# A perceiver layer on one core: the feed-forward's second half spills into the next pass, taps move to VectorE, quantising takes two steps

**Trace summary.** One profiled execution on the slowest core, in us unless ns is written; L12 is line 12 of the kernel. 1 busy time (PEld: TensorE's weight loads), 2 busy tenths in 40 slices (PEclk: granted clock), 3 DMA queues, 4 the chain that ended last, 5 costly groups with the idle time before them and its releaser, 6 DMA issues.

```text
span 1315.2 us, 23724 instructions
## 1 busy us (share of the span) xinstructions
PE 1098.9 (84%) x8772; PEld 582.2 (44%) x8772; DVE 1031.7 (78%) x1892; ACT 934.6 (71%) x1970; POOL 597.2 (45%) x314
## 2 busy tenths in 40 slices
PE   6798999999889889789888989889889889862653
PEld 3354555555444445345444445445444334441221
DVE  7787987776689996867689997866689998715975
ACT  4486777877889986656979986756988886734422
POOL 5121046711369996101259997101269993002630
PEclk9898999999999999979999999979999999975996
DMA  4677665554546564335446654435347552011210
GB/s 130 98 141 151 102 104 86 100 100 93 92 83 132 129 120 88 56 63 113 74 81 132 124 116 100 72 59 108 66 81 121 88 96 43 1 58 21 72 36 8
DMA packets 67523, 116.36 MB, mean 88 GB/s; under 512 B 18128, under 2 KB 44624, under 8 KB 60848
## 3 DMA queue, kind: packets, MB, share of 16 engines
q1 hardware_dynamic: 67408, 114.85, 45.7%
HBM read 60.12 MB, written 1.18 MB: 47 GB/s over the span
## 4 chain that ended last, share of the span: by engine, by line
PE 54%; DVE 19%; ACT 11%; issue 7%; POOL 5%; DMA 3%; SPq 1%; DVEq 0%; POOLq 0%
PE ps_o L724 13%; PE ps_s L711 13%; PE ps_m L699 11%; DVE mx L1229 5%; ACT prob L922 3%; PE misc L746 3%; PE misc L760 3%; DVE hs L1434 2%; PE misc L774 2%; PE misc L807 2%; POOL xc L1189 2%; DVE wbuf L1434 2%; POOL hs L1182 1%; PE misc L829 1%; DMA bc<-bc_scratch 1%
## 5 line engine op out<-in xcount | busy, mean ns | idle before, releaser
L1229 DVE TENSOR_REDUCE mx<-ps_m 128x1 f32<-128x512 f32 x1024 | 655.6, 683 | 178.6 <-PE ps_m L699 176.2
L922 ACT ACTIVATE prob<-ps_s 128x512 f32<-128x512 f32 x1024 | 565.3, 600 | 227.1 <-PE ps_s L711 222.5
L711 PE MATMUL ps_s<-qp,kp 98*128 98x256 bf16 x2048 | 402.6, 279 | 33.0 <-ACT prob L922 32.4
L699 PE MATMUL ps_m<-kp,qp 96*128 96x512 bf16 x1024 | 388.5, 389 | 20.0 <-DVE mx L1229 12.8
L711 PEld LDWEIGHTS ps_s<-qp,kp 98*128 98x128 bf16 x2048 | 169.8, 99 | 293.4 <-ACT prob L922 175.6
L724 PE MATMUL ps_o<-prob,v_all 128*17 128x256 f32 x4096 | 280.6, 393 | 0.7 <-ACT prob L922 0.7
L1146 POOL TENSOR_TENSOR kpart<-krest,kpart 128x512 bf16<-128x512 f32 x55 | 64.2, 1166 | 188.9 <-ACT kpart L963 184.8
L1139 POOL TENSOR_TENSOR krest<-krest,kpart 128x512 f32<-128x512 f32 x28 | 32.4, 1156 | 247.6 <-ACT kpart L945 247.6
L724 PEld LDWEIGHTS ps_o<-prob,v_all 128*17 128x17 f32 x4096 | 95.6, 98 | 110.2 <-issue 58.7
L1104 POOL TENSOR_TENSOR xbuf<-u_s,bc 128x1024 f32<-128x1024 f32 x32 | 78.7, 2458 | 126.5 <-DVE u_s L1408 108.9
L699 PEld LDWEIGHTS ps_m<-kp,qp 96*128 96x128 bf16 x1024 | 101.7, 100 | 73.7 <-DVE mx L1229 37.5
(11 more groups left out here) (225 smaller groups left out, 1234.9 us busy)
## 6 DMA issues: line engine op xcount, KB each, us to landing
kp<-kpart SPq DMA_DIRECT2D x378, 128.0 KB, 3.3
ctx_c<-in_ctxT SPq DMA_DIRECT2D x109, 256.0 KB, 3.3
bc<-bc_scratch SPq DMA_DIRECT2D x128, 128.0 KB, 3.6
qp<-qpart SPq DMA_DIRECT2D x384, 8.0 KB, 3.2
wbuf<-in_winT SPq DMA_DIRECT2D x4, 1024.0 KB, 8.0
x_next<-in_x SPq DMA_DIRECT2D x8, 256.0 KB, 3.7
wbuf<-in_woutT SPq DMA_DIRECT2D x3, 512.0 KB, 6.2
wbuf<-in_wgT SPq DMA_DIRECT2D x2, 512.0 KB, 4.4
```

The costliest lines, as they stand in the source:

```text
L699: mm(ps_m[:, U % 3, :], qp[0:SROWS, slot, t * P:(t + 1) * P], kp[0:SROWS, slot, c * 512:(c + 1) * 512], start=True, stop=True).then_inc(s_ ...
L711: last = mm(ps_s[:, i % 2, j * NQ:(j + 1) * NQ], kp[0:MROWS, slot, k * P:(k + 1) * P], qp[0:MROWS, slot, :], start=True, stop=True)
L922: f(prob[:, T % 3, half * 512:(half + 1) * 512], ps_s[:, i % 2, :], ACT.Exp).then_inc(s_exp, 1)
L1229: v.tensor_reduce(mx[:, head % 2, t, c:c + 1], ps_m[:, U % 3, :], AX_X, ALU.max).then_inc(s_red, 1)
```

**Timings so far.**

| | before |
|---|---|
| median of 3 runs | 1317.72 us (1315.36 to 1317.85) |
| profiled execution, its own time | 1316.96 us |
| its span | 1315.2 us |
| PE busy | 1098.9 us (84%) |
| DVE (VectorE) busy | 1031.7 us (78%) |
| ACT (ScalarE) busy | 934.6 us (71%) |
| POOL (GpSimd) busy | 597.2 us (45%) |
| chain that ended last | PE 54%, DVE 19%, ACT 11%, issue 7%, POOL 5% |
| mean granted TensorE clock | 0.941 |

**Computes.**

```
x = x + xattn(layernorm(x), ctx)            # 16 heads of 16, 4096 keys
x = x + mamba(layernorm(x))                 # in_proj, conv of 4 taps + bias, silu, scan of 16 states, gate, out_proj
x = x + ffn(layernorm(x))

act_quant(x): scale = 127 / max(max|x| over the row, 1e-5)
              q = clip(round(x * scale), -128, 127) / scale
ffn(x): g = act_quant(x) @ ternary(w_gate).T;  u = act_quant(x) @ ternary(w_up).T
        h = relu(g)**2 * u                   # 1024 wide
        return act_quant(h) @ ternary(w_down).T
```

**Modification.** The feed-forward gets buffers for each row tile (in tiles that are free by then), its gate is squared in place, and in passes 1 and 2 its end moves to entries (16, s), which become steps of head 0 of the next pass; the last batch's keeps its places. The result `x2` moves to the space of `bc`. ScalarE makes only tap 0 of the convolution; VectorE adds taps 1 to 3 in 12 multiply-adds of 256 columns per batch. The quantiser takes the lower clip away and joins the upper one with the last step.

```
+FFN_LAST = (((13, 7), (14, 1), (14, 2), (14, 3), (14, 2), (14, 4), (14, 4), (14, 5), (14, 6), (15, 1), (15, 3)),
+            ((14, 5), (14, 6), (14, 7), (15, 2), (14, 7), (15, 3), (15, 3), (15, 4), (15, 5), (15, 5), (15, 7)))
+FFN_AT = (((13, 7), (14, 1), (14, 2), (14, 3), (14, 2), (14, 5), (14, 6), (14, 7), (15, 0), (15, 3), (15, 5)),
+          ((14, 5), (14, 7), (15, 1), (15, 2), (15, 1), (15, 4), (15, 5), (15, 6), (15, 7), (16, 2), (16, 4)))
...
-        at = iter([(1, 5), (1, 6), (1, 6), (1, 7), (2, 0), (2, 1), (2, 2), (2, 3)])
-        for tap in range(4):
+        job(1, 5, "tap", 0)
+        job(1, 6, "tap", 1)
+        at = iter([(1, 6), (1, 7), (2, 0), (2, 1), (2, 2), (2, 3)])
+        for tap in range(1, 4):
             for half in range(2):
-                job(*next(at), "tap", tap, half)
+                job(*next(at), "conv", tap, half)
...
-        for t, at in enumerate((((13, 7), (14, 1), (14, 2), (14, 3), (14, 2), (14, 4), (14, 4), (14, 5), (14, 6), (15, 1), (15, 3)),
-                                ((14, 5), (14, 6), (14, 7), (15, 2), (14, 7), (15, 3), (15, 3), (15, 4), (15, 5), (15, 5), (15, 7)))):
+        for t, at in enumerate(FFN_LAST if b == B - 1 else FFN_AT):
...
+def _with_spilled(kind):
+    tables = [_timetable(b)[kind] for b in range(B)]
+    merged = []
+    for b in range(B):
+        table = {at: list(uses) for at, uses in tables[b].items() if at[0] < NH}
+        for (h, s), uses in (tables[b - 1].items() if b else ()):
+            if h >= NH:
+                table[h - NH, s] = list(uses) + table.get((h - NH, s), [])
+        merged.append(table)
+    return merged
...
-        x2 = xm
+        x2 = bc[:, 0, :, :]
-        f_hq = d_b[:, 0:FI]
-        f_hT = d_b[:, FI:2 * FI].rearrange("p (a b) -> p a b", a=FT)
-        f_relu = flat(hs)
-        f_sq = flat(dA)
-        f_h = flat(dBu)
+        f_hq = [d_b[:, t * FI:(t + 1) * FI] for t in range(QT)]
+        f_hT = [flat(xc).bitcast(BF16)[:, t * FI:(t + 1) * FI] for t in range(QT)]
+        f_h = (flat(dBu), flat(zs))
...
                 if kind == "tap":                      # ScalarE
-                    tap, half = what[1:]
...
-                    dst = (xc, delta, u_s, delta)[tap]
+                    half = what[1]
                     for e in (2 * half, 2 * half + 1):
-                        last = f(dst[:, e, :], xpad[:, e, tap:tap + NQ], ACT.Identity, scale=cw_s[:, e, tap:tap + 1],
-                                 bias=cb_s[:, e:e + 1] if tap == 0 else 0.0)
+                        last = f(xc[:, e, :], xpad[:, e, 0:NQ], ACT.Identity, scale=cw_s[:, e, 0:1], bias=cb_s[:, e:e + 1])
...
-                if kind == "tap" and what[1] and what[2]:     # GpSimd
...
-                    g.tensor_tensor(flat(xc), flat(xc), flat(src), ALU.add).then_inc(s_conv, 1)
...
             def quantise(src, dst, scale):             # VectorE
                 link(v.tensor_scalar(src, src, scale, ROUND, ALU.mult, ALU.add))
-                link(v.tensor_scalar(src, src, ROUND - 128.0, ROUND + 127.0, ALU.max, ALU.min))
-                return v.tensor_scalar(dst, src, -ROUND, None, ALU.add)
+                return v.tensor_scalar(dst, src, ROUND + 127.0, -ROUND, ALU.min, ALU.add)
...
+                if kind == "conv":
+                    tap, half = what[1:]
...
+                    for e in (2 * half, 2 * half + 1):
+                        last = v.scalar_tensor_tensor(xc[:, e, :], xpad[:, e, tap:tap + NQ], cw_s[:, e, tap:tap + 1],
+                                                      xc[:, e, :], ALU.mult, ALU.add)
+                    last.then_inc(s_conv, 1)
...
                 if kind == "up":
-                    if t:
-                        dve.wait_ge(s_hq, nth_mix(b, 2 * QT, 2 * t + c - 1))
...
                 if kind == "quantise_h":
-                    if t and c == 0:
-                        full_wait(dve, b, ("hT", t - 1))
```

More of the change, by code:

```diff
@@ L78, in bank @@
     def bank(h, s, *use):
-        banks.setdefault((h, s), []).append(use)
+        banks.setdefault((h, s), []).append((b, use))
     def job(h, s, *what):
-        jobs.setdefault((h, s), []).append(what)
+        jobs.setdefault((h, s), []).append((b, what))
     def mixer():
@@ L210, in has_v @@
     return b < B - 1 or not v_unit(h)[2]
-TABLES = [_timetable(b) for b in range(B)]
-BANKS = [t[0] for t in TABLES]
-JOBS = [t[1] for t in TABLES]
+def _with_spilled(kind):
[8 more added lines that the diff above has]
+    return merged
+BANKS, JOBS = _with_spilled(0), _with_spilled(1)
 MIXER = ("wo", "in", "xproj", "dt", "mixout", "xqT", "gate", "up", "hT", "down")
-MIXER_JOBS = ("o_norm", "tap", "silu", "softplus_nabs", "softplus_exp", "softplus_u", "softplus_ln",
+MIXER_JOBS = ("o_norm", "tap", "conv", "silu", "softplus_nabs", "softplus_exp", "softplus_u", "softplus_ln",
               "softplus_sum", "start_y", "decay", "state", "gate_y", "x_scale", "quantise_x", "h_max",
@@ L227, in _order @@
 def _order(table, keep=lambda what: True):
-    return [what for h in range(NH) for s in range(STEPS) for what in table.get((h, s), ()) if keep(what)]
+    return [what for h in range(NH) for s in range(STEPS) for bb, what in table.get((h, s), ()) if bb == B - 1 and keep(what)]
 USES_FIRST = [("K", 0), ("K", 1), ("xnT", "att"), ("K", 2), ("q", 0), ("K", 3), ("q", 1)]
@@ L239 @@
     for _s in range(STEPS):
-        LAST += [_w for _w in beside(B - 1, _h, _s) if _w[0] in MIXER + MIXER_JOBS or "mix" in _w or "ffn" in _w or "out" in _w]
+        LAST += [_w for _bb, _w in beside(B - 1, _h, _s)
+                 if _bb == B - 1 and (_w[0] in MIXER + MIXER_JOBS or "mix" in _w or "ffn" in _w or "out" in _w)]
 def units_at(T):
@@ L260, in has_sums @@
     return head > 0 and (head - 1) % NH > 0
-ALL_BANKS = [(SETUP, 0, _u) for _u in BANKS_FIRST]
+ALL_BANKS = [(SETUP, 0, (SETUP, _u)) for _u in BANKS_FIRST]
 for _b in range(B):
@@ L266 @@
         ALL_BANKS += [(_b, _T, _u) for _u in BANKS[_b].get((_T // STEPS, _T % STEPS), [])]
-ALL_BANKS += [(AFTER, 0, _u) for _u in LAST_BANKS]
+ALL_BANKS += [(AFTER, 0, (AFTER, _u)) for _u in LAST_BANKS]
 NTH_USE, _used, _last = {}, [0, 0], 0
@@ L277 @@
     _used[_last] += 1
-    NTH_USE[_b, _u] = (_last, _used[_last])
+    NTH_USE[_u] = (_last, _used[_last])
 def nth(b, per, n, first=0):
@@ L493, in fill_wait @@
                 eng.wait_ge(s_xfree[k], n - 1)
-            if SPARE_BEHIND.get(b) == use:
+            if SPARE_BEHIND.get(b) == (b, use):
                 eng.wait_ge(s_scan, nth_mix(b, 2 * NS, 2 * NS))
@@ L550, in mixer_side @@
                         sp.wait_ge(s_tern, 1)
+                    else:
+                        free_wait(sp, b - 1, ("mixout", QT - 1))
                     sp.dma_start(win_s, winT).then_inc(s_win, 16)
@@ L564, in mixer_side @@
                     sp.wait_ge(s_bcw, nth_mix(b, 16, 16))
+                    if b > 1:
+                        sp.wait_ge(s_out, (b - 1) * 16)
                     load_bc(0)
@@ L644, in _ @@
                             load_head(ahead, [s - 1])
-                        for what in beside(b, h, s):
+                        for bb, what in beside(b, h, s):
                             if what[0] in ("K", "V"):
@@ L652, in _ @@
                                     load_ctx(b + 1 if later or h + 1 == NH else b, what[0], c)
-                            if b:
-                                mixer_side(b, what, out[b - 1:b])
+                            if bb:
+                                mixer_side(bb, what, out[bb - 1:bb])
                         if b < B - 1 and (h, s) == (0, 7):
@@ L848, in fill @@
                     for i in range(FT):
-                        last = nc.tensor.transpose(px_b[:, i * P:(i + 1) * P], f_hq[:, i * P:(i + 1) * P], id_b[:, :])
+                        last = nc.tensor.transpose(px_b[:, i * P:(i + 1) * P], f_hq[use[1]][:, i * P:(i + 1) * P], id_b[:, :])
                 if kind == "down":
@@ L853, in fill @@
                     for i in range(FT):
-                        last = mm(ps_x[:, 0:D], f_hT[:, i, :], wd_q[:, i, :], start=(i == 0), stop=(i == FT - 1))
+                        last = mm(ps_x[:, 0:D], f_hT[use[1]][:, i * P:(i + 1) * P], wd_q[:, i, :], start=(i == 0), stop=(i == FT - 1))
                 last.then_inc(s_xfull[k], 1)
@@ L889, in _ @@
                                 pass1(U)
-                        for use in BANKS[b].get((h, s), []):
-                            fill(b, use)
+                        for bb, use in BANKS[b].get((h, s), []):
+                            fill(bb, use)
                         if s % 2 == 0:
@@ L1006, in work @@
                 if kind == "tap":
-                    tap, half = what[1:]
[L1008 to L1011, removed]
-                    dst = (xc, delta, u_s, delta)[tap]
+                    half = what[1]
+                    free_wait(act, b, ("in", half))
                     for e in (2 * half, 2 * half + 1):
```

(56 more changed lines are left out.)

**Predicted.** Attention was taken as paced by TensorE (84% busy). Gains of about 14 us (feed-forward), 6 (taps) and 5 (tail) made 25 us, less some 5 for a next limit: 1297 us, between 1286 and 1309.

**After the run.** The kernel now needs 3.1% less time.

| | before | after |
|---|---|---|
| median | 1317.78 us (1315.36 to 1324.64, 4 runs) | 1279.64 us (1275.3 to 1283.33, 4 runs) |
| ratio after / before | | 0.969, 95% interval 0.9656 to 0.9724 |
| profiled execution, its own time; span | 1316.96; 1315.2 us | 1275.3; 1273.5 us |
| mean granted TensorE clock | 0.941 | 0.949 |

A forecast was written before the change was run, and what follows sets the result against it.

The forecast's parts named there:

- The end of the feed-forward: Feed-forward's end, two passes: TensorE waits of 4.1 and 2.4 us and 3 us of half clock mostly won, about 14 us.
- The two-step quantising: Tail: six clips go, four of 0.43 us and two of about 0.3, for 2.3 us.
- The taps: Convolution taps move from ScalarE to VectorE: 2 us in each of three passes, 6 us, plus 2.9 us in the tail.
- The 5 us taken off for a new limit: Whole kernel: some 5 us off the 25 us gain, because a lifted stall is often partly replaced by the next limit.
- The slower end: VectorE's taps delay the maxima and spilled transposes delay next head 0, outweighing gains: 1322 us; slower by over 0.2%, chance 0.04.

**Why the prediction was right in direction and too small.**

The kernel went from 1317.8 to 1279.6 us. The main causes are two, and they add: the feed-forward's new places in the timetable, worth 16 to 18 us (with the old places alone put back the kernel took 1297.5 us), and quantising in two steps instead of three, worth 12 to 14 us (with the clip alone put back it took 1293.3; with both put back 1309.2). 1297 us, between 1286 and 1309, was forecast. Of the 18 us by which the forecast gain of 20 us fell short of the measured 38, the clips in the passes are some 9 to 11 and the places some 7 to 9, while the taps gave some 5 less than forecast.

- **The end of the feed-forward: right in mechanism, too small in size.** The forecast read two waits of TensorE, 4.1 us before the last transposes and 2.4 us for a bank, added 3 us for the half clock behind them, and took 14 us for two passes, less 5 us for a new limit, so about 9; the places measured 15.9 and 17.9, net of what they cost elsewhere. With the old places and the three steps both waits stand in the trace as before (4.1 and 2.8 us). Moving only the last transposes and the product behind them into the next pass took the kernel from 1297.5 to 1286.3 us, so that one wait with its half clock makes up most of it. Before the change the clock was 0.50, the lower of its two levels (1.2 GHz), for 10.2 us from inside this wait on; after it the granted clock of heads 13 to 15 of that pass is 1.00. The Trainium skill, "PSUM — Partial Sum Buffer", section "Engine vs sequencer instructions", says that matmuls start and complete in program order; the trace agrees: behind the transposes that waited 4.1 us, ScalarE's next exponential stood 5.2 us for its scores.
- **The two-step quantising: the step that failed.** The forecast counted the clips only in the tail, "where nothing hides anything", for 2.3 us; their time in the passes it put at nothing, without a reason. With the clip alone put back the kernel took 13.7 us more (11.7 at the old places), and the tail is only 2.0 us of it (3.0).
  - At the old places the traces account for it. There the quantising is the chain that TensorE waits for: the waits in the third pass were 4.1 and 2.8 us with the clip and 3.2 and 1.5 without, and the granted clock of heads 14 and 15 was 0.92 and 0.80 against 1.00 and 0.85. The two heads were 4.7 us longer in each of the second and third pass (46.7 against 41.9 us in the third). With the tail that is 12.4 of the 12.8 us between the two profiled executions.
  - At the new places it is accounted for in part. The two profiled executions lie 16.5 us apart. Head 15 is 2.3 us longer in each of the second and third pass: VectorE is 96% busy there (17.98 of 18.80 us), the clip (0.43 us) and a last step that took 1.28 us instead of 0.43 beside an addition of GpSimd delay the reductions of the maxima, and TensorE stands 1.9 us for a score bank. Head 15 of the fourth pass is 0.9 us longer. Another 8.6 us lie in head 13 of three passes; in the third its waits for the maxima were 1.8 us with the clip and without, but the granted clock was 0.76 against 1.00. Why the clock fell there in the one execution and not in the other stays open.
  - The Trainium skill, "VectorE: DVE Perf Modes", section "Rules for kernel authors", advises for chained operations to lower their count rather than the semaphores between them, and not to fuse for speed. What these runs show agrees with the first, with 12 to 14 us for six operations in each batch, saved by joining two steps in one operation.
- **The taps: too much.** 6 us in the passes and 2.9 in the tail were forecast. With the taps back alone the kernel took 1283.1 us, 3.5 more, not clear of the runs' scatter. The tail's part measured 2.5 us from tap 0's end to the sum's end: ten multiply-adds took 4.05 us, 0.41 each, where the forecast had 0.35. The whole tail was only 0.6 us longer with the taps back. In the passes the gain is some 4 us in the mean of six kernels, with a scatter as large. There six of the 36 multiply-adds began while GpSimd worked and took 1.24 to 1.38 us, against 0.48 for the others.
- **The 5 us taken off for a new limit: about right as a cost.** The spilled part made the next head 0 longer by 1.9 us in each of the third and the fourth pass (17.5 to 19.4 us), 3.8 us in all. The 16 to 18 us of the places are net of this; heads 14 and 15 alone became 14 us shorter in each of two passes, part of it by the two-step quantising. What was too small was the 14 us from which the 5 were taken.
- **The buffers of their own** were not priced in the forecast, and rightly: with one set of buffers at the new places the kernel took 1281.0 us, the same within the interval. Through the timetable alone each buffer is free before its next use.
- **The slower end** (VectorE's new taps holding up the maxima, 1322 us) did not come, but the mechanism exists: it is how the clips cost their time in head 15 at the new places.

What stays open: the sum of the parts as measured one by one (17.9 + 13.7 + 3.5 + 1.4 = 36.5 us) is close to the 38.1 us of the whole, but how much of head 13's share is the clip's, and the taps' share, lie within the scatter. With the places and the clip both put back, so that only the taps and the buffers are new, the kernel was still 12.1 us faster than the kernel before beside it (ratio 0.9928, 0.9892 to 0.9963), while taps and buffers put back one by one cost 3.5 and 1.4 us; the runs do not say where the rest lies.

**What to carry to other kernels.**

Where engines run in program order, put a consumer some steps behind its producer, across a pass's border if need be: that was worth 16 to 18 us here, while separate buffers, which looked like the means, were worth nothing measurable. Price an operation that is taken away by the stretch where it stands, as that stretch will be after the rest of the change, and not by its engine's busy share over the span. VectorE was busy 78% of the span and only 66% of head 15 before the change (16.60 of 25.17 us), yet its quantising was what TensorE waited for; once the waits were gone it was busy 96% of that head. Six short steps per batch were worth 12 to 14 us. Undo the parts of a change crosswise, two by two, before crediting any of them, and look at the granted clock of a stretch before explaining its length.

**What the runs showed of the hardware.**

The tail's clock differs between kernels for the same work. The in-projection's stretch, before and after, as windows:

```profile
1171.40:1186.00 14.60, 9.65 (x32) 7.79 (x32) 2.45 (x2) 8.79 (x20) 0.00 (x0) 0.73 0.00 1
```

```profile
1138.20:1152.20 14.00, 8.89 (x33) 7.20 (x34) 4.93 (x12) 7.10 (x11) 0.00 (x0) 0.87 0.00 1
```

At a mean clock of 0.73 its 32 matmuls took 9.65 us; at 0.87 they took 8.53 (the row's 33 matmuls and 8.89 us take in the first of the next projection). A later projection of 8 matmuls took 3.75 us at the lower level and 1.96 at the full one. The tail became 8.6 us shorter in the profiled runs; taps (2.5) and clips (2.0, by putting them back) explain 4.5, and a higher clock in this stretch and the next projections about 3.4 (1.3 and 2.1 us, by the starts of the operations behind them). The kernel before has one profiled execution, so whether this is the change's is not shown. It is not chance alone: the changed kernel and the three kernels whose tail differs from its in nothing but the buffers of one (old places, shared buffers, only the last product moved) were at the lower level for 71.0 to 71.3 us of the tail, the kernel before for 80.6.

VectorE can be held up by GpSimd. In the setup of the kernel before, eight equal casts of VectorE (512 columns, float to bf16) took 0.43 us each where GpSimd was idle (five) and 1.26 to 1.27 us where they began while an addition of GpSimd ran (three); those three ended 0.28 to 0.29 us behind that addition. The long quantising steps of the kernel with the clip back look alike (1.28 us, ended 0.28 us behind the addition).
